# Biases, norms and attention scores of a two-layer graph kernel taken to other engines and to DMA, in a new item order

**Profiler page.** How to read it: one execution, slowest core, us unless ns; L and a number is a source line. 1 busy time by engine, 2 the same in 40 slices (tenths; PEclk the granted TensorE clock), 3 DMA queues, 4 the chain that set the end, 5 groups by cost and what they waited for, 6 DMA issues and landing times.

```text
span 794.5 us, 14137 instructions
## 1 busy us (share of the span) xinstructions
PE 755.1 (95%) x4948; PEld 677.5 (85%) x4948; DVE 645.0 (81%) x1884; ACT 619.5 (78%) x1406; POOL 59.6 (7%) x49
## 2 busy tenths in 40 slices
PE   2799999999999999999999999999999999999886
PEld 2588888899898989889898998989898898988875
DVE  4668886889779897889878897798978898787876
ACT  2757779697978889597986979788895979869656
POOL 1100110010100101001100101001010011000010
PEclk9999999999999999999999999999999999999989
DMA  7100000100040000400022000400004000110011
GB/s 230 42 7 1 28 1 24 57 1 28 2 132 2 8 21 1 133 1 28 1 62 73 0 28 1 133 1 4 25 1 133 1 27 2 50 32 1 5 49 54
DMA packets 52580, 28.43 MB, mean 36 GB/s; under 512 B 1440, under 2 KB 51616, under 8 KB 52512
## 3 DMA queue, kind: packets, MB, share of 16 engines
q1 hardware_dynamic: 52512, 27.55, 11.7%
HBM read 19.15 MB, written 8.39 MB: 35 GB/s over the span
## 4 chain that ended last, share of the span: by engine, by line
PE 71%; DVE 13%; ACT 9%; DMA 3%; issue 2%; SPq 1%; DVEq 0%
PE ps_b L462 5%; PE ps_a L462 5%; PE ps_b L474 5%; PE ps_a L474 5%; PE ps_b L463 5%; PE ps_a L463 5%; PE ps_b L410 3%; PE ps_a L486 3%; PE ps_b L486 3%; PE ps_a L487 3%; PE ps_a L494 3%; ACT gates_a L569 3%; PE ps_b L487 3%; PE ps_b L494 3%; DMA x_norm_b<-in_x 2%; PE ps_a L410 2%
## 5 line engine op out<-in xcount | busy, mean ns | idle before, releaser
L569 ACT ACTIVATE gates_b<-ps_b,bias 128x256 f32<-128x256 f32 (+2 forms) x312 | 158.9, 566 | 46.1 <-PE ps_b L494 39.5
L569 ACT ACTIVATE gates_a<-ps_a,bias 128x256 f32<-128x256 f32 (+2 forms) x312 | 158.0, 568 | 33.3 <-PE ps_a L494 27.4
L462 PE MATMUL ps_a<-h_hi_a,W_x_hi 128*128 128x256 f32 (+2 forms) x312 | 104.1, 346 | 4.5 <-DVE h_hi_a L689 3.5
L462 PE MATMUL ps_b<-h_hi_b,W_x_hi 128*128 128x256 f32 (+2 forms) x312 | 104.0, 346 | 4.3 <-DVE h_hi_b L689 3.1
L463 PE MATMUL ps_b<-h_hi_b,W_x_lo 128*128 128x256 f32 (+2 forms) x312 | 99.0, 330 | 0.0
L463 PE MATMUL ps_a<-h_hi_a,W_x_lo 128*128 128x256 f32 (+2 forms) x312 | 98.5, 328 | 0.0
L474 PE MATMUL ps_b<-h_lo_b,W_x_hi 128*128 128x256 f32 (+2 forms) x312 | 74.3, 334 | 0.4
L474 PE MATMUL ps_a<-h_lo_a,W_x_hi 128*128 128x256 f32 (+2 forms) x312 | 73.5, 331 | 0.0
L462 PEld LDWEIGHTS ps_b<-h_hi_b,W_x_hi 128*128 128x128 f32 x312 | 59.4, 190 | 10.6 <-issue 4.8
L462 PEld LDWEIGHTS ps_a<-h_hi_a,W_x_hi 128*128 128x128 f32 x312 | 58.9, 189 | 10.0 <-issue 3.8
L486 PE MATMUL ps_b<-t_hi_b,W_h_hi 128*128 128x256 f32 (+2 forms) x192 | 62.9, 334 | 3.0 <-DVE t_hi_b L689 3.0
(11 more groups left out here) (170 smaller groups left out, 1850.6 us busy)
## 6 DMA issues: line engine op xcount, KB each, us to landing
x_norm_b<-in_x SPq DMA_DIRECT2D x8, 512.0 KB, 6.1
x_norm_a<-in_x SPq DMA_DIRECT2D x8, 512.0 KB, 7.2
x_res_b<-in_x SPq DMA_DIRECT2D x8, 512.0 KB, 4.6
x_res_a<-in_x SPq DMA_DIRECT2D x8, 512.0 KB, 5.0
out_x<-xo_b SPq DMA_DIRECT2D x8, 512.0 KB, 3.2
out_x<-xo_a SPq DMA_DIRECT2D x8, 512.0 KB, 3.2
hn_a<-in_WihT SPq DMA_DIRECT2D x2, 256.0 KB, 3.7
hT_a<-in_WhhT SPq DMA_DIRECT2D x1, 256.0 KB, 4.6
```

What stands on the lines that cost most here:

```text
L462: mm(ps, W_x_hi[:, c:c + P], x_hi, start=True, stop=False)
L569: nc.scalar.activation(S.gate[scratch(k)][:, gate, 0:w], S.ps[block.bank][:, 0:w], ACT.Tanh, bias=bias[:, c:c + 1], scale=1.0 if gate == G ...
```

**Timings so far.**

| | before |
|---|---|
| time, median of 3 | 797.37 us |
| profiled execution: time / span of the trace | 796.98 us / 794.5 us |
| PE busy | 755.1 us (95%) |
| DVE busy | 645.0 us (81%) |
| ACT busy | 619.5 us (78%) |
| POOL busy | 59.6 us (7%) |
| 512 KB load of x_norm_b, issue to landing (median) | 6.1 us |
| granted TensorE clock over the span | 0.992 |

**Reference program.**

```python
# x: (128 batches, 128 nodes, 128 features), adj: (128, 128), all fp32
h = relu(layernorm(x))
h = relu(einsum('ts,bsh->bth', adj, h @ Wg0 + bg0))
h = relu(einsum('ts,bsh->bth', adj, h @ Wg1 + bg1))
for p in 1..4:                              # windows of p nodes
    last = lstm_last(Wih[p-1], Whh[p-1], bih[p-1] + bhh[p-1], windows of h)
    h = h.at[:, arange(128 // p) * p + p - 1].set(last)
x = x + h
h = relu(layernorm(x))
Wh = h @ W
e = leaky((Wh @ a1)[:, :, None] + (Wh @ a2)[:, None, :], 0.2)
e = where(adj == 0, -inf, e)
x = x + softmax(e, -1) @ Wh
```

**Modification.** The bias of H becomes a maximum: relu(y + b r) = max(y, -b r) + b r; VectorE takes the maximum with -b r while it empties H's bank (ScalarE emptied it before), and what is left over is folded into the bias that is added after M. Norms are handled by halves of a group, with eps, the power and the shift on GpSimd. Scores: in all rounds but the last, the column s2 is written from SBUF to DRAM and read back to all 128 partitions, GpSimd adds the mask in place, and VectorE adds s1. Constants arrive packed in two transfers; LSTM weights in four. Order tables, the accounting of banks (one list over the whole program) and the loads and stores, which now stand in the order too, are new.

```diff
+LOOP = {
+    "A": """U.0 U.1 m.0-1 m.1-1 H.0 M.0 H.1 R.0 r.0 M.1 g.0 n.0+1 R.1 i.0 t.0 r.1 m.2-1 m.4-1 o.0 m.3-1 w.0 h.0 g.1
+        o.1 i.1 l.0 t.1 w.1 h.1 l.1 m.6-1 n.1+1 m.8-1 m.5-1 m.7-1 g.2 V.0-1 i.2 o.2 x.3 t.2 m.9-1 w.2 h.2 l.2
+        g.3 q.3 n.4+1 f.3 o.3 V.1-1 n.2+1 W.0-1 i.3 c.3 t.3 w.3 W.1-1 W.2-1 h.3 rows.0-1 l.3 n.3+1 n.6+1 n.5+1
+        g.4 i.4 o.4 t.4 w.4 h.4 l.4 mask.0-1 x.5 n.8+1 mask.1-1 q.5 g.5 o.5 add.0-1 f.5 leaky.0-1 i.5 c.5
+        top.0-1 t.5 w.5 n.7+1 exp.0-1 add.1-1 h.5 l.5 leaky.1-1 top.1-1 x.6 n.9+1 g.6 exp.1-1 q.6 f.6 o.6 i.6
+        c.6 t.6 w.6 h.6 l.6 g.7 o.7 i.7 PT.0-1 t.7 w.7 PT.1-1 load.0+2 h.7 x.8 l.7 g.8 q.8 o.8 i.8 out.0-1
+        out.1-1 f.8 c.8 x.9 t.8 w.8 h.8 l.8 q.9 g.9 o.9 f.9 i.9 c.9 t.9 x.10 w.9 h.9 l.9 g.10 q.10 f.10 i.10
+        o.10 c.10 out.2-1 t.10 w.10 T.0 store.0-1 T.1 res.0+1""".split(),
+    "B": """h.4 n.0+1 l.4 mask.0-1 n.1+1 g.5 add.0-1 q.5 o.5 f.5 i.5 c.5 t.5 w.5 x.6 n.2+1 leaky.0-1 h.5 l.5 top.0-1
...
+def placed(word, base):
+
+    at = max(word.find("+"), word.find("-"))
+    return (word, base) if at < 0 else (word[:at], base + int(word[at:]))
+
+
+def merge(turns, table, base):
+    words = {name: iter(table[name]) for name in "AB"}
+    return [(name, *placed(next(words[name]), base)) for name in turns]
+
+
+PROGRAM = merge(START_TURNS, START, 0)
+for period in range(1, ROUNDS - 1):
+    PROGRAM += merge(LOOP_TURNS, LOOP, period)
+PROGRAM += merge(END_TURNS, END, ROUNDS - 1)
...
+EMPTIER = {"U": "act", "H": "dve", "M": "dve", "R": "dve", "T": "dve", "V": "act", "W": "act", "S": "dve",
            "PT": "act", "out": "dve"}
...
             elif kind == "H":
-                take(pe, S, r, parts, mine[0])
-                wait_emptied(pe, S, r, S.blocks[f"U.{k}"][0])
-                ps = S.ps[mine[0].bank][:, :]
-                mm(ps, Wg0_sb[:, :], half(S.U, k), start=True, stop=False)
-                mm(ps, b0_rows[:, :], r_rows[:, :], start=False, stop=True).then_inc(S.filled[part], 1)
+                b = block(item)
+                take(pe, S, b)
+                wait_emptied(pe, S, block(f"U.{k}"))
+                mm(S.ps[b.bank][:, :], Wg0_sb, half(S.U, k), start=True, stop=True).then_inc(S.filled, 1)
             elif kind == "M":
...
+            elif kind == "bias" and k == 1:
+                pe.wait_ge(neg_B_ready, 1)
+                mm(A.ps[1][:, 0:P], neg_B[:, :], Wg1_sb, start=True, stop=True).then_inc(prep_mm, 1)
...
-            elif kind == "H":
-                empty(mine[0], half(S.h1, k), ACT.Relu)
...
         def dve_norm(dve, S, N, g, piece):
 
             if piece < 4:
-                if piece == 0 and N is S.norm[0]:
-                    dve.wait_ge(S.x_norm_in, (g + 1) * 16)
-                elif piece == 0:
-
-                    dve.wait_ge(S.emptied["dve"][LSTM], 1 + (g + 1) * total(LSTM, "dve"))
+                if N is S.norm[0]:
+
+                    if g == 0 and piece == 0:
+                        dve.wait_ge(S.x_first_in, 16)
+                    elif piece == (2 if g == 0 else 0):
+                        dve.wait_ge(S.x_norm_in, (g + 1) * 16)
+                elif piece in (0, 2):
+                    wait_emptied(dve, S, S.block[f"T.{piece // 2}", piece // 2, g])
                 for b in range(2 * piece, 2 * piece + 2):
                     last = nc.vector.bn_stats(N.stats[:, b, :], N.x[:, b * P:(b + 1) * P])
-                if piece == 3:
+                if piece in (1, 3):
                     last.then_inc(N.stats_ready, 1)
-            elif piece == 4:
-                dve.wait_ge(N.stats_ready, g + 1)
-
-                nc.vector.tensor_copy(N.var[:, 0:1], N.stats[:, GB - 1, 1:2])
-                for b in range(GB):
+            elif piece < 6:
+                h = piece - 4
+                dve.wait_ge(N.stats_ready, 2 * g + h + 1)
+                for b in range(h * BB, (h + 1) * BB):
                     last = nc.vector.bn_aggr(N.mv[:, b, :], N.stats[:, b, :])
                 last.then_inc(N.moments_ready, 1)
-            elif piece == 5:
-                dve.wait_ge(N.moments_ready, g + 1)
-                nc.vector.tensor_scalar(N.var[:, :], N.mv[:, :, 1], EPS, None, ALU.add).then_inc(N.var_ready, 1)
-            elif piece == 6:
-                dve.wait_ge(N.rstd_ready, g + 1)
-                nc.vector.scalar_tensor_tensor(N.shift[:, :], N.mv[:, :, 0], -1.0, N.rstd[:, :], ALU.mult, ALU.mult)\
-                    .then_inc(N.shift_ready, 1)
-
-        def dve_item(dve, S, r, item, parts):
+
+        def dve_item(dve, S, g, item):
             kind, k = split(item)
-            mine = S.blocks.get(item)
...
+            elif kind == "H":
+
+                b = block(item)
+                if g == 0:
+                    dve.wait_ge(neg_B_ready, 1)
+                wait_filled(dve, S, b)
+                nc.vector.tensor_tensor(by_batch(half(S.h1, k), BB), by_batch(S.ps[b.bank][:, :], BB),
+                                        neg_B[:, :].unsqueeze(1).to_broadcast([P, BB, P]), ALU.max)\
+                    .then_inc(S.emptied["dve"], 1)
...
             elif kind == "add":
-                block = S.blocks[f"S.{k}"][0]
-                wait_filled(dve, S, q, block)
-                nc.vector.tensor_tensor(by_batch(half(S.prob, k), BB), by_batch(S.ps[block.bank][:, :], BB),
-                                        S.WhX[:, k * BB:(k + 1) * BB, S1:S1 + 1].to_broadcast([P, BB, P]), ALU.add)\
-                    .then_inc(S.emptied["dve"][part], 1)
+                s = by_batch(half(S.prob, k), BB)
+                first = S.WhX[:, k * BB:(k + 1) * BB, S1:S1 + 1].to_broadcast([P, BB, P])
+                if spreads(g):
+                    dve.wait_ge(S.masked, g * 2 + k + 1)
+                    nc.vector.tensor_tensor(s, s, first, ALU.add).then_inc(S.scored, 1)
+                else:
+                    b = block(f"S.{k}")
+                    wait_filled(dve, S, b)
+                    nc.vector.tensor_tensor(s, by_batch(S.ps[b.bank][:, :], BB), first, ALU.add)\
+                        .then_inc(S.emptied["dve"], 1)
             elif kind == "leaky":
-                wait_emptied(dve, S, q, S.blocks[f"S.{k}"][0])
+                if spreads(g):
+                    dve.wait_ge(S.scored, g * 2 + k + 1)
+                else:
+                    wait_emptied(dve, S, block(f"S.{k}"))
                 s = half(S.prob, k)
                 nc.vector.scalar_tensor_tensor(s, s, ALPHA, s, ALU.mult, ALU.max).then_inc(S.leaky_ready, 1)
...
+            elif kind == "bias" and k == 0:
+
+                dve.wait_ge(prep_mm, 1)
+                nc.vector.tensor_scalar(neg_B[:, :], A.ps[0][:, 0:P], b0_column, -1.0, ALU.mult, ALU.mult)\
+                    .then_inc(neg_B_ready, 1)
+            elif kind == "bias" and k == 1:
+                dve.wait_ge(bg1_in, 16)
+                dve.wait_ge(prep_mm, 3)
+                nc.vector.tensor_tensor(M_bias[:, :], bg1_bc[:, :], A.ps[1][:, 0:P], ALU.subtract)\
+                    .then_inc(M_bias_ready, 1)
...
         def pool_norm(pool, N, g, piece):
-            if piece == 5:
-                pool.wait_ge(N.var_ready, g + 1)
-                nc.gpsimd.tensor_tensor(N.rstd[:, :], N.var[:, :], neg_half[:, :], ALU.pow).then_inc(N.rstd_ready, 1)
-
-        def pool_item(pool, S, r, item, parts):
+            if piece in (6, 7):
+                h = piece - 6
+                c = slice(h * BB, (h + 1) * BB)
+                pool.wait_ge(N.moments_ready, 2 * g + h + 1)
+                nc.gpsimd.tensor_scalar(N.neg_mean[:, c], N.mv[:, c, 0], -1.0, None, ALU.mult)
+                nc.gpsimd.tensor_scalar(N.var[:, c], N.mv[:, c, 1], EPS, None, ALU.add).then_inc(N.var_ready, 1)
+                pool.wait_ge(N.var_ready, 2 * g + h + 1)
+                nc.gpsimd.tensor_tensor(N.rstd[:, c], N.var[:, c], neg_half[:, c], ALU.pow).then_inc(N.rstd_ready, 1)
+                pool.wait_ge(N.rstd_ready, 2 * g + h + 1)
+                nc.gpsimd.tensor_tensor(N.shift[:, c], N.neg_mean[:, c], N.rstd[:, c], ALU.mult)\
+                    .then_inc(N.shift_ready, 1)
...
+                pool_norm(pool, S.norm[1], g, k)
+            elif kind == "mask":
+                if g == 0:
+                    pool.wait_ge(mask_ready, 2)
+                pool.wait_ge(S.rows_in, (g + 1) * 16)
+                s = by_batch(half(S.prob, k), BB)
+                nc.gpsimd.tensor_tensor(s, s, mask[:, :].unsqueeze(1).to_broadcast([P, BB, P]), ALU.add)\
+                    .then_inc(S.masked, 1)
...
+        def spread_rows(sp, S, g):
+
+            to, there = score_rows[S.s], S.rows_out
+            wait_emptied(sp, S, S.block["W.2", 2, g])
+            sp.dma_start(to.rearrange("b t -> t b"), S.WhX[:, :, S2], allow_slow_non_contiguous=True)\
+                .then_inc(there, 16)
+            sp.wait_ge(there, (g + 1) * 16)
+            sp.dma_start(S.prob[:, :], to.rearrange("b t -> (b t)").unsqueeze(0).to_broadcast([P, COLS]))\
+                .then_inc(S.rows_in, 16)
+
...
```

(275 more changed lines are left out.)

551 lines of the change are left out of this document (239 added, 312 removed).

**Estimate beforehand.** The prediction took TensorE to set the pace mid-run. From 797.4 us it took 38 for bias matmuls and score blocks and 4 for the start, and added back 3 for VectorE: 758 us, range 744 to 775.

**Effect.** Change in run time: +7.8%.

The changed kernel takes 859.86 us, the median of 4 runs (858.3 to 862.21), against 797.57 us before (4 runs, 797.17 to 798.6): a ratio of 1.0781, 95% interval 1.0751 to 1.0812. It is slower by 62 us.

The account below looks back on a forecast made before the run.

Parts of the forecast that it names:

- TensorE's saving: Bias matmuls and score blocks leave TensorE, which sets the pace mid-run: together 38 us off the time.
- a late arrival: Score rows through DRAM land too late, VectorE stands at the first scores' addition: about 814 us; slower 0.07.
- this disturbance: In the loop, GpSimd's 28 mask additions over half groups may disturb VectorE; no size of its own.
- an allowance of 3 us for all of VectorE: 3 us added back: VectorE about 90% busy in the loop, more TensorE waits on it, possible GpSimd disturbance.
- The bias products: Bias matmul behind each H leaves TensorE: 32 of them, 0.63 us each, 20.2 us saved.
- the score blocks: Four broadcast transposes and the mask product leave TensorE in seven of eight rounds: 28 blocks, 0.65 us each, 18.2 us.
- The start: First 20 us: VectorE's chain of row constants goes, half a group of x comes first; 4 us saved.
- a busy share of 99.6%: Mid-run TensorE, busy 99.56 of 100 us, sets the pace, so work leaving it should leave the time.

**Why the prediction was wrong.**

**The main cause.** The changed kernel is 62 us slower because the score rows arrive late. The column s2 of a group goes to DRAM as 1024 values of 4 bytes each; that write lands after 8.2 to 11.2 us, the read to all partitions takes 3.4 to 5.2 more and the first mask addition 1.3. VectorE, which works in order, stood at the addition of s1 in all 14 stream rounds, 83.1 us in all, and TensorE ran dry behind it. A round (one group of each stream) became 105.6 us long (the start of a stream's H, 172.64 to 700.56 us over five rounds) where it had been 92.9 us (190.81 to 655.40). With the same 4 KB written as 128 pieces of 32 bytes the write took 1.4 us, no wait was left, the round took 90.8 us (165.67 to 619.49) and the kernel 762.5 us (it writes other values than s2, so this times the transfer and is no kernel to use). With the scores left on TensorE it took 773.8 us. These five rounds before, after, and with the pieces of 32 bytes (length, then busy us and matmuls of TensorE first; the clock is third from the end):

```profile
190.81:655.40 464.59, 462.46 (x3092) 418.63 (x3091) 394.68 (x1161) 382.22 (x870) 36.38 (x20) 1.00 0.12 35
172.64:700.56 527.92, 463.86 (x2973) 422.71 (x2972) 412.49 (x1121) 373.80 (x851) 129.61 (x180) 0.94 0.16 41
165.67:619.49 453.82, 446.84 (x2973) 403.10 (x2972) 413.08 (x1121) 375.06 (x851) 130.54 (x181) 1.00 0.16 48
```

The Trainium skill has a rule for such a write in "DMA: Bandwidth & Descriptors", under "Rules for kernel authors": a strided last dimension becomes one descriptor per element and should be made contiguous. This trace agrees: there were 15,761 packets under 512 bytes with the pieces of 4 bytes and 3,216 with those of 32, and the difference of 12,545 is 14 writes of 896 pieces and one packet more.

**The step that failed.** The prediction took it that TensorE's saving would come out because the rows would be there in time: its sum has no term for their way through DRAM. It gave a late arrival 7% and, from a 512 KB load that lands in 6.1 us, thought of a lateness of 4 us in 14 stream rounds, 814 us. So the mechanism was named, but its size and its chance were not worked out; measured were 5.9 us of wait on average in the 14, and 859.9 us. No row of the kernel before has a transfer of many 4-byte pieces, so the load was no measure for it; and the place was not looked at. What counts is the distance in time between the last eviction of W and the addition of s1: VectorE got there 8.7 to 9.9 us after the eviction (12.9 in stream A's last round). A write, a read and a mask addition in a row had to fit into that. They took 14.4 to 16.6 us with pieces of 4 bytes, and about 6.5 with pieces of 32 (1.4 + 3.8 + 1.3).

**What stood on top of the waits.** 13 of the 28 additions of s1 took 1.73 to 1.76 us and not 0.69, since the first masked half released VectorE just as GpSimd began its second mask addition: 13 x 1.04 = 13.5 us. The prediction had named this disturbance, but inside an allowance of 3 us for all of VectorE. Waits and stretching are 83.1 + 13.5 = 96.6 us, and the changed kernel is 859.9 - 762.5 = 97.4 us slower than with the write in 32-byte pieces, where every addition took 0.69 us at most. With the read taking the rows of the round before, the same sum is 21.1 + 7.1 = 28.2 us (seven long additions) against a measured 788.4 - 762.5 = 25.9. The sums fit within 3 us, which leaves little for the slow clock of TensorE after each stop (0.52 and 0.63 of full speed in two stretches of 4 us): VectorE had a backlog then and TensorE was not alone in being behind. The price of the clock by itself was not measured.

**The sum for the rest came out near by luck.** 758 us was forecast; with the cheap write the kernel takes 762.5 us. But the parts were wrong. The bias products were to give 20.2 us in the loop: with them gone and the scores still on TensorE the round fell only from 92.9 to 92.3 us (167.47 to 628.85 over five rounds), 0.6 us where four products of 0.63 us make 2.5. That difference also holds the new order, H's eviction on VectorE and the halved norms, so it is no price of the products alone. Taking the score blocks away as well gave 1.5 us a round, to 90.8, where four of 0.65 us make 2.6. The start, put at 4 us, gave some 23: H of the third group of stream B began at 190.81 us before and at 167.47 us with the scores on TensorE, 8.8 us of it already at the first H (20.99 and 12.17). The end lost about 4 us again (from the last H to the end of the span 139.1 and 142.9 us).

So a busy share of 99.6% was taken for a saturated TensorE, and that step fell too. By the prediction's own figures the pieces that left had held TensorE for 5 x 5.1 = 25.6 us in the five rounds shown above; with the cheap write its busy sum there fell by 15.6 us and the time by 10.8. Part of what left was thus no work that the rest had waited for: the records of the other matmuls cover 10 us more, and idle time rose from 2.1 to 7.0 us. That gaps lie inside the share, because the records overlap and their ends are modelled, is a reading that no run shows by itself. How much of the start's gain comes from the packed constants, the half group or the new order, and what holds the loop at 90.8 us (VectorE is busy 91.7% of 100 us there), was not separated.

**What held.** H's eviction on VectorE and the halved norms did not make the kernel slow: with them, and the scores on TensorE, it is 3% faster than before, and TensorE's granted clock is 1.0. Whether they cost the 3 us that were taken back for VectorE was not separated.

**What to carry to other kernels.**

Before a value is taken through DRAM instead of over an engine, count the pieces of the transfer, not its bytes, and lay the whole chain (write, landing, read, landing, next engine) against the time at which an engine that works in order comes to the result. The work that was saved is small beside a late arrival: the score blocks gave 1.5 us a round, and the late rows cost 14.8. Two ways out are left to try, and no run here shows either with the right scores: placing the consumer later in the order, or gathering the column into one run per partition. The second is no free change: with such runs the rows lie in DRAM node by node and not batch by batch, so the read, or what follows it, has to put up with the other order. And a busy share near 100% on overlapping records is no proof that work taken off that engine will come off the time: compare the length of a round. Here 5.1 us of TensorE's work left a round and 2.1 us came off it.

**What the runs showed of the hardware.**

A write of 4 KB from 128 partitions to DRAM took 8.2 to 11.2 us in 1024 pieces of 4 bytes and 1.4 to 2.1 us in 128 pieces of 32 bytes. From two writes of the same stream, (10.73 - 1.43) us / 896 pieces are about 10 ns for each further piece, as an estimate. A read of 512 KB issued 0.4 us ahead of such a write on the same queue landed after up to 10.9 us; issued after the write of 32-byte pieces had landed, it took 3.7 and 3.8 us in the median of the two streams.

An addition on VectorE with both inputs in SBUF took 1.73 us beside a mask addition on GpSimd that had begun just before, and 0.69 us by itself. In one place it began at 341.71 us; GpSimd's pair of mask additions lasted from 340.41 for 2.48 us, to 342.89; the addition ended 0.55 us later. The Trainium skill states the rule in "SBUF — State Buffer", under "Who interferes with whom": a VectorE instruction with two SBUF inputs and a GpSimd instruction that reads SBUF do not share, and the second to start waits for the first. The trace agrees, with the 1.04 us more.

An addition of the mask over 128x512 fp32 took GpSimd 1.26 to 1.29 us in the changed kernel, while VectorE adds over the same shape in 0.69.
